# Three copies of the dt rows in DRAM, and a shifted start for each state

## What was changed

Each store of `dt` or `dt*x` to `spread` is issued three times, to three copies of the channel's eight head rows, so that a channel has 24 rows in DRAM. A fetch no longer reads the same eight rows for each of the 16 states: state n reads eight consecutive rows beginning at row n. The eight heads of state n therefore stand rotated by n on its partitions, and the constants that depend on it (the B and C weights, the selection matrix, `A_log`) are permuted to match. Each partition still gets one piece of 4 KB from DRAM in a fetch.

```diff
+K_STATE = K_HM3 + H
+K_END = K_STATE + P
+COPIES = 3
...
-        spread = nc.dram_tensor("spread", [2, NT, P, 2, TOK], F32, kind="Internal").ap()
+        spread = nc.dram_tensor("spread", [2, NT, DT, COPIES * H, 2, TOK], F32, kind="Internal").ap()
...
-                sp.dma_start(spread[par, T, :, w, :], val[:, w, T, :]).then_inc(s_wr[w][T], 16)
+                for k in range(COPIES):
+                    sp.dma_start(spread[par, T, :, H * k:H * k + H, w, :], val[:, w, T, :]).then_inc(s_wr[w][T], 16)
...
                     for w in range(2):
-                        sp.wait_ge(s_wr[w][T], 16 * (c + 1))
+                        sp.wait_ge(s_wr[w][T], 16 * COPIES * (c + 1))
                 nonneg(sp, s_h, n - AHEAD + 1)
-                sp.dma_start(rows[:, i % AHEAD, :, :], spread[par, T, r:r + H, :, :].partition_broadcast(N)
-                             ).then_inc(s_ld[i % AHEAD], 16)
+                first = spread[par, T, NQ * s + q, 0, 0, :]
+                row = 2 * TOK
+                source = bass.AP(first.tensor, first.offset, [[row, N], [row, H], [1, row]])
+                sp.dma_start(rows[:, i % AHEAD, :, :], source).then_inc(s_ld[i % AHEAD], 16)
...
-                                      head_of_ch.unsqueeze(1).to_broadcast([P, N, H]), ALU.mult)
+                                      state_head, ALU.mult)
...
+    head = (rows // H + rows) % H
+    c[:, K_STATE:K_STATE + P] = rows[:, None] % H == head[None, :]
...
-        for h in range(H):
-            c[h::H, K_YSEL + 32 * q + 8 * q + h] = 1
+        c[rows, K_YSEL + 32 * q + 8 * q + head] = 1
...
-        "a_log_in": np.ascontiguousarray(np.transpose(np.asarray(L0_attn_A_log), (2, 0, 1))).reshape(P, DI),
+        "a_log_in": np.asarray(L0_attn_A_log)[head, :, rows // H],
```

More of the change, by code:

```diff
@@ L104 @@
 K_HM3 = K_ONE + 1
-K_END = K_HM3 + H
+K_STATE = K_HM3 + H
+K_END = K_STATE + P
+COPIES = 3
 C_CW, C_CB = 0, NT * TAPS
@@ L213, in build @@
         head_of_ch = cst[:, K_HM2:K_HM2 + H]
+        state_head = cst[:, K_STATE:K_STATE + P].rearrange("p (n h) -> p n h", n=N)
         order = cst[:, K_ORD:K_ORD + TT * E].rearrange("p (t e) -> p t e", t=TT)
@@ L342, in spread_out @@
                     nonneg(sp, s_h, DI * (c - 1))
-                sp.dma_start(spread[par, T, :, w, :], val[:, w, T, :]).then_inc(s_wr[w][T], 16)
+                for k in range(COPIES):
+                    sp.dma_start(spread[par, T, :, H * k:H * k + H, w, :], val[:, w, T, :]).then_inc(s_wr[w][T], 16)
             def fetch(c, i, par):
                 T, q, s = channel(i)
-                r = H * (NQ * s + q)
                 n = DI * c + i
@@ L423, in step @@
                                 pool.wait_ge(s_dt, 2 * ca + T + 1)
-                                nonneg(pool, s_wr[1][T], 16 * ca)
+                                nonneg(pool, s_wr[1][T], 16 * COPIES * ca)
                                 pool.tensor_tensor(val[:, 1, T, :], val[:, 0, T, :], xc[:, par, T, :],
@@ L791, in softplus @@
                 dve.wait_ge(s_spa, 6 * c + 3 * T + 3)
-                nonneg(dve, s_wr[0][T], 16 * c)
+                nonneg(dve, s_wr[0][T], 16 * COPIES * c)
                 nonneg(dve, s_dx, 2 * (c - 1) + T + 1)
```

## The computation

```python
dt = softplus(einsum('blhr,hrd->blhd', dtr, W_dt) + b_dt)
A = -exp(A_log)                                  # [head, channel, state]
def step(hstate, inp):
    dt_t, B_t, C_t, x_t = inp
    dA  = exp(dt_t[..., None] * A)
    dBx = dt_t[..., None] * B_t[:, :, None, :] * x_t[..., None]
    hstate = dA * hstate + dBx
    return hstate, einsum('bhdn,bhn->bhd', hstate, C_t)
```

## Where the time went without the edit

| | before |
|---|---|
| time, median of 3 runs | 700.14 us (695.83 to 712.05) |
| the profiled execution's own time | 705.66 us |
| its span in the trace | 703.9 us |
| TensorE matmul busy | 560.0 us (80%) |
| VectorE busy | 534.5 us (76%) |
| ScalarE busy | 444.3 us (63%) |
| GpSimd busy | 443.8 us (63%) |
| bytes moved by DMA, mean rate | 152.50 MB, 217 GB/s |

### Its profile

One profiled execution on the slowest core, in us unless ns is written; L12 is line 12 of the kernel. 1 busy time (PEld: TensorE's weight loads), 2 busy tenths in 40 slices (PEclk: granted clock), 3 DMA queues, 4 the chain that ended last, 5 costly groups with the idle time before them and its releaser, 6 DMA issues. The chain is left out here.

```text
span 703.9 us, 9394 instructions
## 1 busy us (share of the span) xinstructions
PE 560.0 (80%) x2448; PEld 272.9 (39%) x2448; DVE 534.5 (76%) x883; ACT 444.3 (63%) x870; POOL 443.8 (63%) x404
## 2 busy tenths in 40 slices
PE   1654654199999889989968989898998895899697
PEld 0212111043554345435542545243543452355364
DVE  3018778989999997999588989789798979886300
ACT  2434643458787867787557867686768775376254
POOL 0016456556897688768666879477875887578123
PEclk9966857598999899999989999889999998699799
DMA  6059999999999999999999999999999999792000
GB/s 203 0 138 242 235 245 253 253 250 249 275 287 268 217 259 281 264 223 254 258 231 229 224 257 250 238 244 251 251 242 249 257 267 283 217 231 61 15 1 16
DMA packets 56888, 152.50 MB, mean 217 GB/s; under 512 B 5806, under 2 KB 19270, under 8 KB 56838
## 3 DMA queue, kind: packets, MB, share of 16 engines
q1 hardware_dynamic: 56838, 151.96, 88.0%
HBM read 141.46 MB, written 10.49 MB: 216 GB/s over the span
## 5 line engine op out<-in xcount | busy, mean ns | idle before, releaser
L399 POOL TENSOR_TENSOR prod<-state,cmat 128x512 f32<-128x512 f32 x256 | 322.8, 1275 | 130.0 <-DVE state L763 100.0
L467 ACT ACTIVATE rows<-rows,neg_a 128x512 f32<-128x512 f32 x256 | 178.6, 720 | 94.5 <-DMA rows<-spread 87.9
L744 DVE TENSOR_TENSOR ps_dr<-rows,ps_ab 128x512 f32<-128x512 f32 x256 | 173.7, 679 | 29.5 <-DMA rows<-spread 13.0
L763 DVE TENSOR_TENSOR_SCAN state<-rows,carry,ps_dr 128x512 f32<-128x512 f32 x128 | 162.7, 1272 | 9.1 <-ACT rows L467 7.7
L763 DVE TENSOR_TENSOR_SCAN state<-rows,ps_dr 128x512 f32<-128x512 f32 x128 | 155.0, 1211 | 12.6 <-ACT rows L467 11.5
L656 PE MATMUL ps_c<-xn2T,w 128*128 128x512 f32 x224 | 129.4, 662 | 16.6 <-ACT hid L503 16.5
L675 PEld LDWEIGHTS ps_c<-w,hid 128*128 128x128 f32 x896 | 113.4, 194 | 36.1 <-issue 36.1
L675 PE MATMUL ps_c<-w,hid 128*128 128x128 f32 x896 | 124.3, 284 | 0.0
L503 ACT ACTIVATE hid<-ps_c,b 128x512 f32<-128x512 f32 x112 | 77.0, 688 | 50.0 <-PE ps_c L656 49.7
L598 PE MATMUL ps_y<-prod,cst 128*32 128x512 f32 x512 | 79.0, 693 | 7.3 <-POOL prod L399 7.3
L442 POOL TENSOR_TENSOR acc<-scaled,acc 128x512 f32<-128x512 f32 x56 | 71.3, 1273 | 19.1 <-ACT scaled L513 17.2
(11 more groups left out here) (102 smaller groups left out, 485.2 us busy)
## 6 DMA issues: line engine op xcount, KB each, us to landing
rows<-spread SPq DMA_DIRECT2D x256, 512.0 KB, 10.0
spread<-val SPq DMA_DIRECT2D x32, 256.0 KB, 9.7
xt<-x_in SPq DMA_DIRECT2D x8, 256.0 KB, 6.2
xres<-x_in SPq DMA_DIRECT2D x8, 256.0 KB, 9.3
block_out<-acc SPq DMA_DIRECT2D x8, 256.0 KB, 2.4
w<-w_in SPq DMA_DIRECT2D x1, 1024.0 KB
cw_b<-conv_w_in SPq DMA_DIRECT2D x1, 512.0 KB, 4.0
cst<-consts_in SPq DMA_DIRECT2D x1, 158.0 KB, 2.6
```

What stands on the lines that cost most here:

```text
L399: pool.tensor_tensor(prod[:, n_mod(i), :], state[:, n_mod(i), :], cmat[:, par, :], ALU.mult).then_inc(s_pr, 1)
L467: act.activation(rows[:, i % AHEAD, 0, :], rows[:, i % AHEAD, 0, :], ACT.Exp, scale=neg_a[:, d:d + 1]).then_inc(s_de, 1)
L744: dve.tensor_tensor(ps_dr[i % DRB][:, :], rows[:, i % AHEAD, 1, :], ps_ab[par][:, :], ALU.mult).then_inc(s_dr, 1)
L763: dve.tensor_tensor_scan(state[:, n_mod(i), :], rows[:, i % AHEAD, 0, :], ps_dr[i % DRB][:, :], initial, ALU.mult, ALU.add).then_inc(s_h, 1)
```

## A guess before measuring

The fetch queue was taken to set the pace, VectorE just behind. 40 us less queue, of which about 32 reach the end, plus 10 us of waits gave 22 us less: 678 us, range 650 to 742.

## On the chip

Run time went up by 1.0%.

With the change the kernel takes 708.45 us (median of 20 runs), the kernel before, run beside it, 702.77 us (median of 20). The ratio is 1.0102, with a 95% interval of 1.0068 to 1.0135: slower by 1.0%, about 7 us. The profiled execution took 711.56 us with a span of 709.8 us.

A forecast was written before the change was run, and what follows sets the result against it.

The forecast's parts named there:

- what sets the pace: From 200 to 400 us the fetch queue sets the pace most of the time, with VectorE just behind.
- the bytes: Two more copies of 32 stores of 256 KB add 16.8 MB to 152.5 MB, 11%; break-even at about 280 GB/s.
- the rate: Fetches by 16 states from differing addresses lift the DMA rate from 252 to about 300 GB/s, 40 us less queue.
- The stores: The two extra copies of each store to `spread` would take 67 us of queue at 250 GB/s.
- The wait for the stores: Next chunk's fetches wait for stores ahead, 25.4 us in 7 waits; grows 1 to 2 us each, some 10 us.
- The strongest way to the other side: Rate independent of rows read together: extra bytes lengthen the queue, 40 to 60 us lost, 745 us; 30% for slower by over 2%.

## Afterwards

### Why the prediction was wrong

**The main cause of the outcome.** The change pays for something that brings next to nothing. It was to take 22 us off, and the kernel became about 7 us slower (all ratios here are to the kernel before): the rotation leaves the limit of the fetch nearly where it was, and the extra stores cost time. Two kernels that differ from the changed one in one part show this. With the three stores and the new layout but without the rotation, the kernel took 713.64 us, a ratio of 1.0153 (1.0066 to 1.0240) against 1.0102 (1.0068 to 1.0135) for the changed kernel: the intervals overlap, and the mean fetch packets are 250.3 and 248.2 ns. With the rotation, but with the two extra copies stored for the first two chunks only (the later chunks then read stale rows), it took 696.41 us, 0.9924 (0.9852 to 0.9996): 48 stores fewer, and 1.8% less time than the changed kernel. With the new layout, single stores and no rotation the ratio was 0.9857 (0.9761 to 0.9954), so by that pair the extra stores cost 3.0%, about 21 us, and the layout gave back about 10 us, a small gain and an uncertain one. 21 less 10 is 11, and the 7 us measured lie within what these intervals leave open.

**What was right: what sets the pace.** The prediction said that the fetch queue is full and VectorE just behind it. When the fetch packets fell to 196 ns, in a kernel that fetched 128 different rows in 128 equal steps, each DMA engine had 148 us less fetching to do (550.1 to 402.5 us), and the time fell by only 4.6%, about 33 us. VectorE was then busy for 468.3 of the 500 us between 100 and 600 us, where it had been 442.8 before. It was not alone behind the queue: the chain of work that ended last spent 54% of that kernel's span on TensorE and 14% on VectorE.

**What was right: the bytes.** 16.8 MB more, 11%, and a break-even at a rate of about 280 GB/s. The rate from 100 to 600 us came to just that, 280 GB/s after 253, and the kernel ended 1% slower. That the rate met the break-even is no merit of the rotation: without it three stores gave 276 GB/s.

**The step that failed: the rate.** The prediction took it that engines reading the same rows slow each other, and that different addresses would lift the rate from 252 to 300 GB/s. In the single microseconds from 60 to 620 us in which fetch packets alone began (over 40 of them), the rate was 247 GB/s before, 260 in the changed kernel, and 266 in the kernel with three stores and no rotation. The evidence was 331 GB/s at the start of the kernel, where "mostly distinct addresses" are read. But those transfers differ from the fetches in more than their addresses: from 8 to 12 us, 696 of the 1017 packets have 1024 bytes and 299 have 2048, and none has the fetches' 4096. A fetch that read a single row 128 times, the most shared source possible, had packets of 196.5 ns and a kernel of 672.17 us; one that read 113 different rows, but in the form of the kernel before, 16 blocks of 8 rows, had 257.0 ns and 701.89 us. (Neither leaves the right rows for the scan.) So the rate hangs mainly on the form of the source, 128 equal steps or 16 times 8, and the change keeps the slower form: 16 states times 8 heads. What different rows give within that form is small: about 10 ns of a packet's 265 by the rotation where values are stored once, and 2 ns over the whole kernel (7 ns from 250 to 600 us) where they are stored three times.

The Trainium skill, "DMA: Bandwidth & Descriptors", section "The descriptor swizzle", says that in a transfer to 128 partitions each DMA engine writes the partitions of one port of SBUF, the on-chip memory (a port is one of the entries by which DMA data reaches it).
**The stores were mis-sized, in two ways.** The prediction put them at 67 us of queue, at the fetches' 250 GB/s. The packet records give 43.2 us more per engine for them, and where stores stand among the fetches the engines move more, in some slices over 400 GB/s. From 415 to 425 us of the changed kernel, in 40 slices:

```profile
DMA  8899999999999979999998998999999999999999
GB/s 262 320 393 377 418 402 418 410 434 410 410 352 352 295 246 377 279 246 328 361 246 279 377 295 254 360 336 279 344 385 377 393 418 385 418 426 475 385 426 434
DMA packets 1408, 3.59 MB, mean 359 GB/s; under 512 B 156, under 2 KB 156, under 8 KB 1408
```

A stretch of the kernel before with fetches almost alone, 290 to 300 us, has a mean of 260 GB/s at an almost full share:

```profile
DMA  9999999999999999998799899989759659998999
GB/s 262 262 246 262 279 262 246 262 262 262 262 262 279 262 246 262 262 229 213 229 311 246 197 279 377 377 246 295 229 147 246 131 213 426 328 262 262 262 229 229
DMA packets 718, 2.60 MB, mean 260 GB/s; under 512 B 84, under 2 KB 84, under 8 KB 717
```

Moreover the fetch packets themselves became shorter with more stores in the queue: from 264.4 to 250.3 ns with two more copies of each store and nothing else changed. That took 28.9 us of fetching off each engine, the new layout 6.5 and the rotation 4.3; together they are the 39.7 us that stand against the stores' 43.2, and so 11% more bytes needed only 3.5 us more per engine. The rise in GB/s is the stores' own bytes: from 100 to 600 us they went from 7.3 to 22.0 MB, and the fetches from 114.1 to 113.3 MB.

**The wait for the stores.** The prediction added 10 us because the first fetches of a half chunk wait until the stores ahead of them have landed. That wait did not grow: 20.9 us in 7 waits after 25.4. The stores' delay shows at the start instead, where nothing is buffered: the first scan began 2.3 us later, at 55.71 us after 53.38. It is the stores' doing: with the new layout and single stores the first scan began at 52.56 us, with three stores and no rotation at 55.47 us.

**The strongest way to the other side was half right.** It said that if the rate does not depend on which rows are read together, 40 to 60 us are lost, 745 us (a time outside the range of 650 to 742 that was given). The condition was nearly true, the price was not, since it counted the stores at the fetches' rate. Three stores without the rotation cost 1.5% against the kernel before, and 3.0% against the same layout with single stores. The two errors, a rate that did not come and stores that were cheaper than counted, partly cancel, and that the time lies no further from the forecast is luck.

**What stays open.** Why fetch packets get shorter with more stores was not isolated. It is not only that stores stand among them: in the microseconds in which fetch packets alone began, they had a mean of 251.5 ns with three stores and 269.6 ns with single ones, in the same layout and without the rotation. The layout's gain was not isolated either: 0.9857 with fetch packets only 3 ns shorter; it may also lie in the store's own form, which became 16 blocks of eight rows. Why the form 16 times 8 is the slower one was not shown. A gain in time by the rotation of up to about 1.5% cannot be excluded by these intervals.

### What to carry to other kernels

Before paying for another address pattern, test whether addresses matter at all: one kernel that fetches all different rows and one that fetches a single row (neither leaves the right data for the result) show as a pair whether sharing is the trouble. Do it in the very form of access pattern that the kernel will have, since here the form was worth 61 ns of 257 a packet and the choice of rows about 10. And a higher rate in GB/s is no gain in itself when the change has added bytes: compare the packet times of the transfers that the critical engine waits for.

### What the runs showed of the hardware

- A 512 KB fetch to 128 partitions in pieces of 4 KB had packets of 196 ns (median 159) when its DRAM source was 128 equal steps, of one row or of zero, and 248 to 268 ns when it was 16 steps with 8 rows inside. Its issue on SyncE took 320 ns in the first form and 515 ns in the second.
- DMA engines reading one and the same 4 KB row were no slower than DMA engines reading 128 different ones, with a source of 128 equal steps: 196.5 and 195.8 ns a packet, 672.17 and 671.63 us.
- In the form 16 times 8 the fetch by itself ran at 247 to 266 GB/s at a full share of the DMA engines, over the microseconds in which fetch packets alone began. Where stores from SBUF to DRAM stood in the same queue, the rate was higher: 362 GB/s on average over the 116 microseconds of the changed kernel in which at least 16 packets of 2048 bytes began, and 410 to 434 in single slices of 0.25 us. The means of a 2048-byte packet were 91 to 104 ns, 45 to 52 ns per KB; that of a 4096-byte fetch packet was 62 to 67 ns per KB.
- With three times the stores in the queue and nothing else changed, the fetch packets' mean fell from 264.4 to 250.3 ns, and no less where no store packet began in the same microsecond (269.6 to 251.5 ns). The cause is open.
